# A graph layer's gathers: one more tile a round copied by ScalarE, two by VectorE, single-row transfers out of the first rounds, indices in 16 bits

**Profiler page.** How to read it: one execution, slowest core, us unless ns; L and a number is a source line. 1 busy time by engine, 2 the same in 40 slices (tenths; PEclk the granted TensorE clock), 3 DMA queues, 4 the chain that set the end, 5 groups by cost and what they waited for, 6 DMA issues and landing times. The chain is left out here.

```text
span 4195.7 us, 75009 instructions
## 1 busy us (share of the span) xinstructions
PE 2267.3 (54%) x6066; PEld 1100.9 (26%) x6066; DVE 1587.2 (38%) x4251; ACT 1591.8 (38%) x12491; POOL 3057.5 (73%) x3223
## 2 busy tenths in 40 slices
PE   6555656565555555555754565555555555555530
PEld 5223323232222222222732222222222222222210
DVE  7466777775422222222421222222222222222224
ACT  3144444434444444443322444444444444444310
POOL 5577777777777777776765777777777777777766
PEclk8677677777565665655775657665666666566655
DMA  4333333333333333332333333333333233333333
GB/s 145 94 99 99 99 89 99 99 97 92 98 96 92 95 99 99 89 99 90 106 108 92 98 96 93 99 99 92 98 99 98 89 99 99 97 91 99 96 90 106
DMA packets 229518, 410.54 MB, mean 98 GB/s; under 512 B 99771, under 2 KB 129782, under 8 KB 229014
## 3 DMA queue, kind: packets, MB, share of 16 engines
q0 software_dynamic: 102464, 157.59, 15.6%
q10 hardware_dynamic: 33208, 158.80, 9.7%
q1 hardware_dynamic: 93342, 89.91, 7.3%
HBM read 232.59 MB, written 173.44 MB: 97 GB/s over the span
## 5 line engine op out<-in xcount | busy, mean ns | idle before, releaser
L525 POOL DMA_INDIRECT rows<-y_table,idx x2998 | 2838.4, 947 | 1009.8 <-issue 899.7
L832 ACT ACTIVATE single<-wide 96x1 f32 x12288 | 1457.9, 199 | 2036.2 <-issue 1785.5
L681 PE MATMUL pair_a<-rows,ident 128*128 128x384 f32 (+1 forms) x1496 | 1030.9, 786 | 1594.3 <-DMA rows<-y_table,idx 1593.6
L976 DVE SCALAR_TENSOR_TENSOR run_rows<-run_rows,mask,pair_a 128x96 f32<-128x96 f32 x2992 | 938.8, 314 | 2357.3 <-PE pair_a L681 1956.6
L699 PE MATMUL pair_a<-w_edge,ea_sb 128*128 128x384 f32 x1496 | 984.2, 755 | 46.5 <-DMA ea_sb<-edge_attr_t 42.3
L681 PEld LDWEIGHTS pair_a<-rows,ident 128*128 128x128 f32 x1496 | 326.0, 268 | 2314.7 <-DMA rows<-y_table,idx 2305.2
L699 PEld LDWEIGHTS pair_a<-w_edge,ea_sb 128*128 128x128 f32 x1496 | 405.2, 291 | 289.3 <-issue 213.8
L954 DVE TENSOR_TENSOR hot_p<-ps_iota,dst_p 128x512 bf16<-128x512 f32 x391 | 267.8, 685 | 19.9 <-issue 19.7
L525 POOL DMA_INDIRECT agg<-run_table,end_row x200 | 195.9, 980 | 63.4 <-issue 60.4
L954 DVE TENSOR_TENSOR hot_c<-ps_iota,dst_c 128x400 bf16<-128x400 f32 x391 | 220.6, 564 | 0.0
L720 PE MATMUL ps_count<-hot_c,hot_p 128*128 128x100 bf16 x1564 | 153.3, 251 | 54.2 <-DVE hot_c L954 52.9
(11 more groups left out here) (113 smaller groups left out, 663.3 us busy)
## 6 DMA issues: line engine op xcount, KB each, us to landing
run_table<-run_rows ACTq DMA_DIRECT2D x170, 768.0 KB, 3.6
single<-y_table SPq DMA_DIRECT2D x4352, 0.4 KB
rows<-y_table,idx POOLq DMA_INDIRECT x2998, 2.4
ea_sb<-edge_attr_t SPq DMA_DIRECT2D x170, 256.0 KB
run_table<-run_rows ACTq DMA_DIRECT2D x34, 576.0 KB, 2.9
agg<-y_table SPq DMA_DIRECT2D x50, 192.0 KB, 2.6
ea_sb<-edge_attr_t SPq DMA_DIRECT2D x34, 192.0 KB
y_table<-y_sb SPq DMA_DIRECT2D x25, 192.0 KB, 1.9
```

The source lines that it names most:

```text
L525: return pool.indirect_dma_start(out=dst, out_offset=None, in_=table, in_offset=bass.IndirectOffsetOnAxis(ap=index, axis=0))
L681: mm = pe.matmul(out[:, t * D:(t + n) * D], ident[:], rows[s][:, t:t + n, :].rearrange("p t d -> p (t d)"), start=False, stop=t == runs[-1 ...
L832: ins = act.activation(single[q][:, e:e + 1], y_t[:, bass.ds(node, 1)], ACT.Copy)
L976: dve.scalar_tensor_tensor(out=run_rows[r][:, slot, :], in0=last, scalar=mask[:, bass.ds(n * TPB + j, 1)], in1=ps_msg[msg_bank(b)][:, j * ...
```

**Old kernel.**

| what | value |
|---|---|
| time, median of 3 runs | 4201.57 us (4200.07 to 4203.47) |
| profiled execution | 4197.54 us, span 4195.7 us |
| POOL busy | 3057.5 us (73%) |
| PE busy | 2267.3 us (54%) |
| ACT busy | 1591.8 us (38%), 12491 instructions |
| DVE busy | 1587.2 us (38%), 4251 instructions |
| mean granted PE clock | 0.663 of full speed |

**Computes.**

```python
def _egnn_conv(x, src, dst, edge_attr, W_msg, W_edge, W_root, b):
    msg = x[src] @ W_msg + edge_attr @ W_edge
    agg = jax.ops.segment_max(msg, dst, num_segments=x.shape[0])
    agg = jnp.where(jnp.isneginf(agg), 0.0, agg)
    return agg + x @ W_root + b
h = jnp.maximum(_layernorm(x, axis=-1), 0.0)
c1 = jax.nn.leaky_relu(_egnn_conv(h, src, dst, edge_attr, W1_msg, W1_edge, W1_root, b1))
c2 = jax.nn.leaky_relu(_egnn_conv(c1, src, dst, edge_attr, W2_msg, W2_edge, W2_root, b2))
return x + c2
# x: 12500 x 96, src and dst: 200000 (sorted by dst), edge_attr: 200000 x 32, all float32
```

**Change tried.** ACT copies four tiles a round in place of three. DVE copies two more, column by column into PSUM, 16 columns behind the scan of a block, and ACT copies the finished tile to SBUF; this is done where no degrees are counted, from round 9 of the first layer and round 1 of the second. SyncE's tile of single rows begins in the second round. The indices of all copied tiles are loaded once at the start, narrowed by DVE to 16 bits and kept, and 16 of them are loaded into registers at a time, before 8. Dropped code of the index loads of each round is left out here.

```diff
-BY_SP, BY_ACT = "sp", "act"
+BY_SP, BY_ACT, BY_DVE = "sp", "act", "dve"
 
 SINGLES = (
-    Single(BY_ACT, 9, 3, (1, 1)),
-    Single(BY_ACT, 16, 3, (1, 1)),
+    Single(BY_ACT, 8, 3, (1, 1)),
+    Single(BY_ACT, 13, 3, (1, 1)),
+    Single(BY_ACT, 18, 3, (1, 1)),
     Single(BY_ACT, 22, 3, (1, 1)),
-    Single(BY_SP, 22, 2, (0, 0)),
+    Single(BY_SP, 22, 2, (1, 1)),
+    Single(BY_DVE, 11, 3, (9, 1)),
+    Single(BY_DVE, 21, 3, (9, 1)),
...
-CHUNK = 8
+CHUNK = 16
...
-        single_idx = [sb(f"single_idx{q}", [1, P], I32) for q in range(len(SINGLES))]
+        single_idx = sb("single_idx", [len(SINGLES), SUPERS * P], I16)
+        single_idx_wide = wide[0:len(SINGLES), 2 * STEPS:2 * STEPS + SUPERS * P].bitcast(I32)
...
+        by_dve = [q for q, s in enumerate(SINGLES) if s.by == BY_DVE]
+        ps_column = {q: pair_b[0:D, i, 0:P] for i, q in enumerate(by_dve)}
...
-        SPLIT_STEPS = 5
+        SPLIT_STEPS = 6
...
+        def chunk_of_block(b, w):
+
+            at = 0
+            for q in by_dve:
+                if q in w.active and at <= b < at + P // CHUNK:
+                    return q, (b - at) * CHUNK
+                at += P // CHUNK + 2
+            return None
+
+        def group_of_last_chunk(q):
+
+            b = by_dve.index(q) * (P // CHUNK + 2) + P // CHUNK - 1
+            return max(g for g in range(NG) if FIRST[g] <= b)
...
                 chunks = [(q, c) for q in mine if q in w.active for c in range(0, P, CHUNK)]
                 for q, c in chunks[len(chunks) * g // NG:len(chunks) * (g + 1) // NG]:
-                    first = SINGLES[q].first
                     if c == 0:
-                        eng.wait_ge(s_single_idx[q], (u + (1 - first[0] + k * (SUPERS - first[1]))) * 16)
-                        eng.nop(nofuse=True)
                         wait(eng, m.messages, (u - 1) * SB + SINGLES[q].block + 1)
                         eng.nop(nofuse=True)
-                    eng.load(held, single_idx[q][:, c:c + CHUNK])
+                    eng.load(held, single_idx[q:q + 1, bass.ds(u * P + c, CHUNK)])
                     for r in range(CHUNK):
                         node = eng.snap(held[r], min_val=0, max_val=NBLK * BLOCK - 1)
                         place(q, c + r, node)
-                    if c + CHUNK == P:
-                        load_idx(u + 1, q)
-            return part, load_first_idx, last_idx_loaded
+            return part
...
-                        if k == 0:
-                            load_first_idx()
...
+                        if g == NG - 1:
+                            sp.wait_ge(s_split, SPLIT_STEPS)
...
+            sp.dma_start(single_idx_wide, src_single).then_inc(s_single_idx, 16)
...
+                def copy_columns(u, q):
+                    act.wait_ge(m.columns_made[q], singles_upto(u, q, k))
+                    act.nop(nofuse=True)
+                    wait(act, m.messages, (u - 1) * SB + SINGLES[q].block + 1)
+                    act.activation(single[q][:], ps_column[q], ACT.Copy).then_inc(m.single_made[q], 1)
...
                     if g:
                         store(u, g - 1)
+                        for q in by_dve:
+                            if q in w.active and group_of_last_chunk(q) == g - 1:
+                                copy_columns(u, q)
...
+                place = place_columns(k)
...
+                        chunk = chunk_of_block(b, w)
+                        if chunk:
+                            place(u, *chunk)
+                return step
+
+            def place_columns(k):
+
+                m = edges[k]
+                held = [dve.alloc_register(f"dve_row{k}_{r}") for r in range(CHUNK)]
+
+                def step(u, q, c):
+                    if c == 0:
+                        wait(dve, m.single_made[q], singles_upto(u, q, k) - 1)
+                        dve.nop(nofuse=True)
+                        dve.wait_ge(m.y_t_copied, NBLK)
+                    dve.load(held, single_idx[q:q + 1, bass.ds(u * P + c, CHUNK)])
+                    for r in range(CHUNK):
+                        node = dve.snap(held[r], min_val=0, max_val=NBLK * BLOCK - 1)
+                        ins = dve.tensor_copy(ps_column[q][:, c + r:c + r + 1], y_t[:, bass.ds(node, 1)])
+                    if c + CHUNK == P:
+                        ins.then_inc(m.columns_made[q], 1)
...
+            def narrow_single_idx():
+                dve.wait_ge(s_single_idx, 16)
+                split_link(dve.tensor_copy(single_idx[:], single_idx_wide))
...
-    src_single = np.stack([src_tiles[[*range(SUPERS), s.first[1]], :, s.block * TPB + s.tile] for s in SINGLES], axis=1)
+    src_single = np.stack([src_tiles[:, :, s.block * TPB + s.tile].reshape(-1) for s in SINGLES])
```

More of the change, by code:

```diff
@@ L14 @@
 I32 = mybir.dt.int32
+I16 = mybir.dt.int16
 P = 128
@@ L204, in build @@
         s_junk = sem("junk_rows_cleared")
-        s_single_idx = [sem(f"single_idx_loaded{q}") for q in range(len(SINGLES))]
+        s_single_idx = sem("single_idx_loaded")
         s_root_stored = [sem(f"root_stored{s}") for s in range(2)]
@@ L251, in __init__ @@
                 self.y_turned = sem(f"y_turned{k}")
+                self.columns_made = {q: sem(f"columns_made{k}_{q}") for q, s in enumerate(SINGLES) if s.by == BY_DVE}
                 self.y_t_copied = sem(f"y_t_copied{k}")
@@ L365, in one_by_one @@
             held = [eng.alloc_register(f"{who}_row{k}_{r}") for r in range(CHUNK)]
[L367 to L376, removed]
             def part(u, g, w):
@@ L446, in place_row @@
                     sp.dma_start(single[q][e:e + 1, :], y_table[bass.ds(node, 1), :]).then_inc(m.single_made[q], 16)
-                rows_part, load_first_idx, last_idx_loaded = one_by_one(sp, BY_SP, k, place_row)
+                rows_part = one_by_one(sp, BY_SP, k, place_row)
                 def load_group(u, g):
@@ L478, in step @@
                                 load_y(a)
+                        if g == NG - 1:
+                            sp.wait_ge(s_split, SPLIT_STEPS)
                     rows_part(u, g, w)
-                return step, last_idx_loaded
+                return step
             def store_out(a, s, u):
@@ L492, in _ @@
             sp.dma_start(run_table[JUNK:JUNK + P], ones[:, 0:D]).then_inc(s_junk, 16)
-            over_edges(sp, 0, load_edges(0)[0])
+            over_edges(sp, 0, load_edges(0))
             load_node_weights(sp, 1)
@@ L501, in _ @@
             over_nodes(sp, store_node_rows)
-            step, last_idx_loaded = load_edges(1)
-            over_edges(sp, 1, step)
-            last_idx_loaded()
+            over_edges(sp, 1, load_edges(1))
             for s in range(2):
@@ L834, in place_column @@
                         ins.then_inc(m.single_made[q], 1)
-                columns_part, load_first_idx, last_idx_loaded = one_by_one(act, BY_ACT, k, place_column)
+                columns_part = one_by_one(act, BY_ACT, k, place_column)
+                def copy_columns(u, q):
[3 more added lines that the diff above has]
+                    act.activation(single[q][:], ps_column[q], ACT.Copy).then_inc(m.single_made[q], 1)
                 def copy_y_t(a):
@@ L864, in step @@
                         store(u, g - 1)
+                        for q in by_dve:
+                            if q in w.active and group_of_last_chunk(q) == g - 1:
+                                copy_columns(u, q)
                     elif not (isinstance(u, int) and u == 0):
                         store(u - 1, NG - 1)
-                return step, store, last_idx_loaded
+                return step, store
             def store_all_runs(k):
-                step, store, last_idx_loaded = store_runs(k)
+                step, store = store_runs(k)
                 over_edges(act, k, step)
                 store(SUPERS - 1, NG - 1)
-                if k == 1:
-                    last_idx_loaded()
             load_node_weights(act, 0)
@@ L1124, in _ @@
             split_column()
+            narrow_single_idx()
             dve.wait_ge(s_const, CONSTANTS)
```

**Outcome.** Run time went up by 53.6%.

| kernel | median | runs | ratio to before (95% interval) |
|---|---|---|---|
| before | 4201.59 us | 4200.07 to 4203.47 | 1 |
| changed | 6453.8 us | 6451.98 to 6454.94 | 1.536 (1.5333 to 1.5386) |

What follows compares the result with a forecast made beforehand. POOL's gathers, one every 1.25 us, were taken to set the pace. From 4201.6 us, 97 for fewer gathers and 89 for emptied first rounds came off and 2 were added: 4018, stated as 4022 for leftover waits, range 4005 to 4070.

Steps and rivals of the forecast that it cites:

- the estimate of ACT's load: ACT's copied columns: 16 short indices load as fast as 8 long, 76 us of a 106 us round; twice as long, 91.
- The way to slower that was named: DVE's copies stretch POOL's gathers from 0.95 to 1.79 us, one per 384 chunks: 322 us, about 4340 us; slower's chance 0.07.
- The fewer gathers: POOL over all rounds: 2920 gathers in place of 2998, 78 fewer at 1.25 us, 97 us saved.
- The emptied first rounds: First rounds without SyncE's 24 single-row transfers (12.75 us): index loads go out earlier, nearly all of 89 us saved.
- three waits of POOL for indices: POOL idle 40.1, 12.5 and 36.5 us in the first rounds, behind SyncE's single-row transfers; nearly all to go.
- DVE's columns: DVE, between scans: four steps of 314 ns in a block that takes POOL 5 us, so 16 columns fit.
- the forecast's own sum: Whole kernel: 4201.6 - 97 - 89 + 2 = 4018 us, before leftover waits made it 4022.
- the narrowing of the indices: At the start of the kernel: narrowing the indices adds some 2 us.

**Why the prediction was wrong.**

**The main cause is the 16-bit index.** A register load takes about 0.21 us for each 16-bit index and 0.064 to 0.068 us for each 32-bit one:

| ACT's load | 8 indices | 16 indices |
|---|---|---|
| 32 bits | 0.545 us | 1.02 us |
| 16 bits | 1.72 us | 3.38 us |

Sixteen 16-bit indices hold as many bytes as eight 32-bit ones and take six times as long to load. With the changed kernel's index tile put back to 32 bits, and nothing else, it took 4065.15 us in place of 6453.8. The size fits: 32 loads a round in 32 rounds, each (3.38 - 1.02) us longer, are 2417 us, and the difference of the two times is 2389 us. That they agree so closely is in part luck, for with 32-bit indices ACT's 32 chunks at 2.81 us are only 90 us of a round of 107.7, and some of the longer loads could have been hidden there. From the other side, the kernel before with 16-bit indices alone went from about 4200 to 5292 us.

**The step that failed** is the estimate of ACT's load. The forecast was 4022 us, with ACT at 76 us a round if 16 short indices load as fast as 8 long ones and 91 us if they take twice as long. Twice was taken as the worst case and it was 6.2 times: ACT needs 166 us for its columns, over POOL's 106 to 109, and the round went to 182 us. The outcome that came, slower, had been given a chance of 0.07, and for another reason. The trace of the kernel before had loads of one width and one size only, so it could not tell time per byte from time per index; the range was drawn as if it could.

The Trainium skill ("Runtime: NRT & Kernel Launch", section "Instruction fetch mechanics") gives about 200 ns a register for loads into registers, even in bulk. It speaks of loads from HBM, while the loads timed here read SBUF. The runs come to the same figure with 16-bit indices (0.21 us); with 32-bit indices they show a third of it (0.064 us), and there the measurement decides.

**The way to slower that was named did not happen.** It was that DVE's many copies stretch POOL's gathers. The mean gather is 946 ns in the changed kernel and 945 ns with 32-bit indices, against 947 before, with 6144 DVE copies in the run; from 2600 to 3600 us of the kernel with 32-bit indices, where DVE copies in every round, it is 942 ns. The stretched gathers at the start stay what they were: the first, beside DVE's mask steps from SBUF to SBUF, takes 1.78 us. The Trainium skill ("SBUF — State Buffer", section "Who interferes with whom") says that DVE's copies can contend with GpSimd when they run in a mode that takes both ports; no contention shows here, where the copies go from SBUF into PSUM.

**The fewer gathers were worth what was forecast.** The forecast had 97 us for 78 gathers fewer at 1.25 us. POOL issues 2920 in place of 2998, still 1.25 us apart when it doesn't wait; in the changed kernel the gain is hidden behind ACT. With 32-bit indices POOL's gathers and the issue before them take 3639 us in place of 3746, 107 us less, since each is also a little shorter.

**The emptied first rounds were worth 76 us, not 89.** The forecast counted three waits of POOL for indices. Those of 40.1 and 36.5 us in the two first rounds are gone (0.6 and at most 1.2 us with 32-bit indices). The third, 12.5 us at the start of the second layer, was never SyncE's single rows: it stands before the layer's very first gather and is still 12.7 us in the changed kernel with 32-bit indices. The view of waits names the same releaser for both; only the place on the timeline tells them apart.

**DVE's columns did not quite fit between the scans.** The forecast had four steps of 314 ns in a block of four gathers, 5.0 us, and let 16 columns fit between without a figure for the columns or for the load before them. With 32-bit indices this is DVE's timeline in the second layer:

```profile
3016.37 1.66 DVE L988 SCALAR_TENSOR_TENSOR run_rows<-run_rows,mask,pair_a 128x96 f32<-128x96 f32 x4
3019.08 2.02 DVE L1010 COPY pair_b<-wide 96x1 f32 x16 [1.05 <-issue]
3021.25 1.66 DVE L988 SCALAR_TENSOR_TENSOR run_rows<-run_rows,mask,pair_a 128x96 f32<-128x96 f32 x4
3023.97 2.02 DVE L1010 COPY pair_b<-wide 96x1 f32 x16 [1.05 <-issue]
3026.16 1.67 DVE L988 SCALAR_TENSOR_TENSOR run_rows<-run_rows,mask,pair_a 128x96 f32<-128x96 f32 x4 [0.16 <-issue]
3030.28 0.41 DVE L1010 COPY pair_b<-wide 96x1 f32 x3 [2.46 <-issue]
3031.01 1.64 DVE L1010 COPY pair_b<-wide 96x1 f32 x13 [0.32 <-issue]
3032.80 1.66 DVE L988 SCALAR_TENSOR_TENSOR run_rows<-run_rows,mask,pair_a 128x96 f32<-128x96 f32 x4
```

From scan to scan it is 4.9 us twice in these rows and 6.6 us once, where the gap before the columns is 2.46 us in place of 1.05 (why, the trace doesn't show). The seven blocks from 3000.30 to 3037.69 us take 5.34 us each, while POOL's 85 gathers are 85 x 1.25 / 23 = 4.62 us a block. PE falls behind over these blocks, messages come late at the end of a round, SyncE's index load behind them too, and POOL waits for indices: 6.0 us in the first layer and 28.1 in the second, 34 us in all. For the kernel with 32-bit indices the sum is then 4201.6 - 97 - 76 + 34 = 4063, measured 4065: in the stated range of 4005 to 4070, 47 us over the forecast's own sum of 4018. That it closes to 2 us is in part luck, since POOL also waits longer before its first step after the rounds of each layer (kernel before, then with 32-bit indices):

```profile
POOL fixed L525 <- issue: 17.8, 2, 8.9
```

```profile
POOL fixed L530 <- issue: 31.6, 2, 16.0
```

These 14 us and a first gather that starts 4.5 us later (65.5 against 61.0 us) are outside the sum, and the gathers' 107 us in place of 97 make up for most of them. Without DVE's tiles these waits vanish and the sum is 4201.6 - 37.5 - 76 = 4088, measured 4087.77; so DVE's two tiles still bring 23 us, of the 60 that 48 gathers are worth. The forecast also gave 2 us to the narrowing of the indices. DVE's step takes 1.28 us in the changed kernel; what it adds to the time is not shown, since the first gather starts 0.1 to 4.5 us later than before from one of these kernels to the next.

**What to carry to other kernels.**

A register load can be paid by the index and not by the byte: before data that feeds registers is made narrower, one load of the new width is to be timed, for here the 16-bit index cost 0.21 us and the 32-bit one 0.064. Loads into registers count as nobody's busy time; a kernel in which no engine is half busy is read from the chain of waits, which names the sequencer's line. When work is moved to an engine with room, its cadence is added up with the loads and all the copies (4.9 us a block at best, 5.34 on average over seven blocks here) and compared with that of the bottleneck after the change (4.62), not before (5.0).

**What the runs showed of the hardware that was not expected.**

A 16-bit index takes over three times as long to load into a register as a 32-bit one: 0.21 us against 0.064 to 0.068 us on ACT, the same in loads of 8 and of 16. DVE and SyncE show the same: 3.59 and 3.43 us for 16 short indices, 1.10 and 1.14 us for 16 long ones. And one load of 16 long indices (1.02 us) was nearly as long as two of 8 (1.09 us), yet the kernel with two was 144 us slower: the gap before a chunk's columns grew from 1.03 to 1.22 us on ACT and from 1.05 to 1.28 us on DVE, and POOL's waits for indices went from 49.2 to 180.1 us. No run shows which of the two engines made them.
